# Cumulative sums of the decays: eight scans, or matmuls with triangular matrices

## The edit

The step sizes dt are transposed first and multiplied by A with tokens on partitions. The sums are then matmuls of F32 operands: a matrix of -1 on and above the diagonal gives the sums by tokens (`p_acs`) and by heads (`p_cum`), a matrix of -1 below it gives what follows each token in its chunk (`p_dec`), and a matrix of -1 everywhere gives the chunks' totals on all partitions (`p_last`). The totals no longer go through DRAM; the sums by heads still do. ScalarE takes over copies out of PSUM from VectorE, and several operations stand at other places of their engine's program. `p_cum` and `p_last` use the PSUM banks of unit 6, which now waits for the exponential of the totals (`e_last`). `state` holds the matrices during the prelude. Declarations and renamed waits are cut.

```diff
+        minus_upto, minus_after, minus_all, a_row = (state[:, i * 128:(i + 1) * 128] for i in range(4))
+        chunk_dec = abc[1][:, :, :].rearrange("p h l -> p (h l)").rearrange("p (c h) -> p c h", c=NCH)
         tab_stage = xch[1][:, :, :].rearrange("p a n -> p (a n)").rearrange(
             "p (s k c h) -> p s k c h", s=HSTEPS, k=4, c=NCH)
         by_step = "p c (s h) -> p s c h"
-        e_stage = bc_next[:, 0, :].rearrange("p (s c h) -> p s c h", s=HSTEPS, c=NCH)
-        dts = bc_next[:, 1, :].rearrange("p (c h) -> p c h", c=NCH)
-        acs_t = gb_halves[:, 1, :, :]
+        e_stage = bc_next[:, 1, :].rearrange("p (s c h) -> p s c h", s=HSTEPS, c=NCH)
+        a_tok = gb_halves[:, 1, :, :]
...
+        p_dec = p_dt
+        p_cum = psum[:, 6:8, :].rearrange("p b n -> p (b n)").rearrange("p (c l) -> p c l", c=NCH)
+        p_last = p_cum
...
-            sp.dma_start(hcol[:, 1:2], a_log.rearrange("(h a) -> h a", a=1)).then_inc(sem["small_in"], 16)
+            sp.dma_start(a_row, a_log.partition_broadcast(128)).then_inc(sem["small_in"], 16)
...
-            sp.wait_ge(sem["scan"], NCH)
+            sp.wait_ge(sem["cum"], 1)
             sp.dma_start(acs_d.rearrange("c h l -> h c l"), cum).then_inc(sem["acs_out"], 16)
-            sp.wait_ge(sem["nacs"], 1)
-            sp.dma_start(last_d, acs_t[127:128, :, :].rearrange("p c h -> p (c h)")).then_inc(sem["last_out"], 16)
-            sp.wait_ge(sem["last_out"], 16)
-            sp.dma_start(abc[1][:, :, :].rearrange("p h l -> p (h l)"),
-                         last_d[0, :].partition_broadcast(128)).then_inc(sem["last_in"], 16)
             sp.wait_ge(sem["acs_out"], 16)
-            sp.wait_ge(sem["dtacs_t"], 2)
...
+            pool.memset(state[:, 0:384], -1.0).then_inc(sem["ones"], 1)
+            pool.wait_ge(sem["ones"], 1)
+            pool.affine_select(out=minus_upto, in_=minus_upto, compare_op=ALU.is_ge, fill=0.0, base=0,
+                               pattern=[[1, 128]], channel_multiplier=-1).then_inc(sem["sums_w"], 1)
+            pool.affine_select(out=minus_after, in_=minus_after, compare_op=ALU.is_ge, fill=0.0, base=-1,
+                               pattern=[[-1, 128]], channel_multiplier=1).then_inc(sem["sums_w"], 1)
...
-            act.activation(hcol[:, 2:3], hcol[:, 1:2], ACT.Exp).then_inc(sem["neg_a"], 1)
+            act.activation(a_row, a_row, ACT.Exp).then_inc(sem["neg_a"], 1)
...
             tanh_unit(conv_no(3), PRE_DST[3])
-            act.wait_ge(sem["nacs"], 1)
-            act.activation(tab_stage[:, :, 1, :, :], acs_t.rearrange(by_step, s=HSTEPS), ACT.Exp).then_inc(sem["e_tab"], 1)
+            act.wait_ge(sem["a_tok"], 1)
+            act.wait_ge(sem["p_tap"], 3)
+            act.activation(tab_stage[:, :, 3, :, :], p_dt.rearrange(by_step, s=HSTEPS), ACT.Copy).then_inc(sem["dt_tab"], 1)
+            act.wait_ge(sem["sums"], 1)
+            act.activation(tab_stage[:, :, 0, :, :], p_acs.rearrange(by_step, s=HSTEPS), ACT.Copy, scale=-1.0
+                           ).then_inc(sem["e_tab"], 1)
+            act.activation(tab_stage[:, :, 1, :, :], p_acs.rearrange(by_step, s=HSTEPS), ACT.Exp).then_inc(sem["e_tab"], 1)
+            act.wait_ge(sem["sums"], 2)
+            act.activation(cum, p_cum, ACT.Copy).then_inc(sem["cum"], 1)
+            tanh_unit(conv_no(4), PRE_DST[4])
             pool_tanh(2)
             unit_high(PRE, PRE % 2, False)
             pre_tap0(5)
-            act.wait_ge(sem["decay_in"], 1)
-            act.activation(acs_t, acs_t, ACT.Exp).then_inc(sem["decay"], 1)
-            tanh_unit(conv_no(4), PRE_DST[4])
-            act.activation(e_stage, last_bc.rearrange(by_step, s=HSTEPS), ACT.Exp).then_inc(sem["e_last"], 1)
+            act.wait_ge(sem["sums"], 3)
+            act.activation(chunk_dec, p_dec, ACT.Exp).then_inc(sem["decay"], 1)
+            act.wait_ge(sem["sums"], 4)
+            act.activation(e_stage, p_last.rearrange(by_step, s=HSTEPS), ACT.Exp).then_inc(sem["e_last"], 1)
+            tanh_unit(conv_no(5), PRE_DST[5])
             pre_tap0(6)
-            tanh_unit(conv_no(5), PRE_DST[5])
             tanh_unit(conv_no(6), PRE_DST[6])
             tok_copies(0, 0, 0, 0)
-            act.wait_ge(sem["dtacs_t"], 2)
             decays(0, 0, 0, 0)
...
-            dve.wait_ge(sem["neg_a"], 1)
-            for i in range(2):
-                dve.wait_ge(sem[f"dt_step{i}"], SOFTPLUS_STEPS)
-            dve.tensor_scalar(a_dt.rearrange("p h l -> p (h l)"), soft.rearrange("p h l -> p (h l)"), hcol[:, 2:3], -1.0,
-                              ALU.mult, ALU.mult).then_inc(sem["dt_a"], 1)
-            dve.memset(xdt[:, 0:CHUNK], 1.0).then_inc(sem["dt_a"], 1)
-            dve.wait_ge(sem["dt_a"], 2)
-            for c in range(NCH):
-                dve.tensor_tensor_scan(cum[:, c, :], xdt[:, 0:CHUNK], a_dt[:, c, :], 0.0,
-                                       ALU.mult, ALU.add).then_inc(sem["scan"], 1)
...
             pre_taps(3)
-            dve.wait_ge(sem["dtacs_t"], 2)
-            dve.tensor_copy(acs_t, p_acs).then_inc(sem["nacs"], 1)
-            dve.tensor_copy(dts, p_dt).then_inc(sem["nacs"], 1)
-            dve.wait_ge(sem["nacs"], 2)
-            dve.wait_ge(sem["p_tap"], 3)
-            dve.tensor_copy(tab_stage[:, :, 3, :, :], dts.rearrange(by_step, s=HSTEPS))
-            dve.tensor_scalar(tab_stage[:, :, 0, :, :], acs_t.rearrange(by_step, s=HSTEPS), -1.0, None, ALU.mult
-                              ).then_inc(sem["nacs"], 1)
             pre_silu(3)
+            dve.wait_ge(sem["neg_a"], 1)
+            dve.wait_ge(sem["dt_t"], 1)
+            dve.tensor_tensor(a_tok, p_dt, a_row.unsqueeze(1).to_broadcast([128, NCH, HEADS]), ALU.mult).then_inc(sem["a_tok"], 1)
             pre_taps(4)
-            dve.wait_ge(sem["nacs"], 3)
-            dve.wait_ge(sem["last_in"], 16)
-            dve.wait_ge(sem["e_tab"], 1)
-            dve.tensor_tensor(acs_t, last_bc, p_acs, ALU.subtract).then_inc(sem["decay_in"], 1)
             pre_silu(4)
+            pre_taps(5)
+            dve.wait_ge(sem["dt_tab"], 1)
             dve.wait_ge(sem["decay"], 1)
-            dve.tensor_tensor(tab_stage[:, :, 2, :, :], acs_t.rearrange(by_step, s=HSTEPS),
-                              p_dt.rearrange(by_step, s=HSTEPS), ALU.mult).then_inc(sem["dtdec"], 1)
-            pre_taps(5)
+            dve.tensor_tensor(tab_stage[:, :, 2, :, :], chunk_dec.rearrange(by_step, s=HSTEPS),
+                              tab_stage[:, :, 3, :, :], ALU.mult).then_inc(sem["dtdec"], 1)
             pre_silu(5)
             pre_taps(6)
             pre_silu(6)
...
             unit(4, 0, 4)
-            pe.wait_ge(sem["scan"], NCH)
+
+            def chunk_sums(dst, weights):
+                for i in range(2):
+                    mm = pe.matmul(dst[:, i * NCH // 2:(i + 1) * NCH // 2, :].rearrange("p c h -> p (c h)"), weights,
+                                   a_tok[:, i * NCH // 2:(i + 1) * NCH // 2, :].rearrange("p c h -> p (c h)"),
+                                   start=True, stop=True)
+                mm.then_inc(sem["sums"], 1)
+
+            for i in range(2):
+                pe.wait_ge(sem[f"dt_step{i}"], SOFTPLUS_STEPS)
             for c in range(NCH):
                 mm = pe.transpose(p_dt[:, c, :], soft[:, c, :], ident[:, :])
-            mm.then_inc(sem["dtacs_t"], 1)
+            mm.then_inc(sem["dt_t"], 1)
+            pe.wait_ge(sem["a_tok"], 1)
+            pe.wait_ge(sem["sums_w"], 2)
+            chunk_sums(p_acs, minus_upto)
+            pe.wait_ge(sem["tap0"], conv_no(3) + 1)
             for c in range(NCH):
-                mm = pe.transpose(p_acs[:, c, :], cum[:, c, :], ident[:, :])
-            mm.then_inc(sem["dtacs_t"], 1)
-            for u in range(5, PRE):
-                unit(u, u % 2, u)
+                mm = pe.matmul(p_cum[:, c, :], a_tok[:, c, :], minus_upto, start=True, stop=True)
+            mm.then_inc(sem["sums"], 1)
+            unit(5, 1, 5)
+            pe.wait_ge(sem["dt_tab"], 1)
+            chunk_sums(p_dec, minus_after)
+            pe.wait_ge(sem["cum"], 1)
+            chunk_sums(p_last, minus_all)
+            pe.wait_ge(sem["e_last"], 1)
+            unit(6, 0, 6)
...
-                                pe.wait_ge(sem["nacs"], 2)
+                                pe.wait_ge(sem["e_tab"], 2)
+                                pe.wait_ge(sem["decay"], 1)
```

More of the change, by code:

```diff
@@ L65, in build @@
     acs_d = nc.dram_tensor("acs_scratch", (NCH, HEADS, CHUNK), F32, kind="Internal").ap()
-    last_d = nc.dram_tensor("last_scratch", (1, NCH * HEADS), F32, kind="Internal").ap()
     tabs_d = nc.dram_tensor("tables_scratch", (HSTEPS, 128, 4 * NCH * HH), F32, kind="Internal").ap()
@@ L72, in build @@
         names = (
-            "x_in0 x_in1 unit_in0 unit_in1 cw_in small_in raw_in tab_in0 tab_in1 abc_in0 abc_in1 acs_out last_out last_in tabs_out "
+            "x_in0 x_in1 unit_in0 unit_in1 cw_in small_in raw_in tab_in0 tab_in1 abc_in0 abc_in1 acs_out tabs_out "
```

(11 more changed lines are left out.)

## The program it belongs to

```python
dt = softplus(proj[..., INTER + CONV_DIM:] + dt_bias)         # 1024 tokens x 128 heads
A = -jnp.exp(A_log)
Ac = (A * dt).reshape(Bz, 8, 128, H).transpose(0, 3, 1, 2)    # 8 chunks of 128 tokens
A_cumsum = jnp.cumsum(Ac, axis=-1)
Lmat = jnp.exp(segment_sum(Ac))                               # from differences of A_cumsum
decay_states = jnp.exp(A_cumsum[..., -1:] - A_cumsum)
decay_chunk = jnp.exp(segment_sum(pad(A_cumsum[..., -1])))    # by the chunks' totals
state_decay = jnp.exp(A_cumsum)
```

## Baseline

| | before |
|---|---|
| median of 3 runs | 1936.72 us (1936.59 to 1938.45) |
| the profiled execution | 1939.17 us, span 1937.4 us |
| busy PE, DVE, POOL, ACT | 1840.6, 1455.9, 1208.3, 988.6 us |
| 0 to 100 us: busy PE, DVE, ACT, POOL | 62.0, 76.5, 46.3, 43.0 us |
| 50 to 60 us: busy PE, DVE, ACT, POOL | 2.11, 10.00, 3.63, 9.71 us |
| 80 to 90 us: busy PE, DVE, ACT, POOL | 2.70, 8.08, 3.79, 4.38 us |

### Profiler output for the unedited kernel

How to read it: one execution, slowest core, us unless ns; L and a number is a source line. 1 busy time by engine, 2 the same in 40 slices (tenths; PEclk the granted TensorE clock), 3 DMA queues, 4 the chain that set the end, 5 groups by cost and what they waited for, 6 DMA issues and landing times. The chain is left out here.

```text
span 1937.4 us, 33856 instructions
## 1 busy us (share of the span) xinstructions
PE 1840.6 (95%) x11560; PEld 1419.7 (73%) x11560; DVE 1455.9 (75%) x1751; ACT 988.6 (51%) x2216; POOL 1208.3 (62%) x947
## 2 busy tenths in 40 slices
PE   6599999999999999999999999999999999788996
PEld 5477777777777777777777777777777777566885
DVE  6877787777776776777677777777777777795778
ACT  5365555555555545555555455555555555432431
POOL 3485757667666667666757667666667766743533
PEclk9799999999999999999999999999999999988998
DMA  3322222122212222222222222212222223101211
GB/s 107 116 93 72 86 77 82 70 81 75 78 56 86 77 80 73 77 86 66 82 77 86 66 82 65 93 50 87 77 85 67 77 80 114 51 22 55 79 35 44
DMA packets 55546, 145.80 MB, mean 75 GB/s; under 512 B 11841, under 2 KB 17089, under 8 KB 51266
## 3 DMA queue, kind: packets, MB, share of 16 engines
q1 hardware_dynamic: 55362, 143.46, 22.4%
HBM read 138.03 MB, written 5.25 MB: 74 GB/s over the span
## 5 line engine op out<-in xcount | busy, mean ns | idle before, releaser
L711 DVE SCALAR_TENSOR_TENSOR xch<-psum,cw,xch 128x1023 f32<-128x1023 f32 x180 | 229.8, 1277 | 185.9 <-ACT xch L535 185.9
L557 ACT ACTIVATE abc<-abc,tabs 128x128 f32<-128x128 f32 x1024 | 312.7, 388 | 46.5 <-POOL abc L429 46.5
L964 PE MATMUL psum<-xt_h,unit_wh 128*128 128x512 f32 x656 | 259.8, 396 | 17.4 <-DVE bc L711 10.0
L964 PE MATMUL psum<-xt_h,unit_wl 128*128 128x512 f32 x656 | 258.5, 394 | 0.0
L964 PE MATMUL psum<-xt_l,unit_wh 128*128 128x512 f32 x656 | 258.4, 394 | 0.0
L479 POOL TENSOR_TENSOR xdec<-xtok,tabs 128x512 f32<-128x512 f32 x112 | 130.6, 1166 | 181.9 <-ACT xtok L562 181.9
L483 POOL TENSOR_TENSOR xdt<-xtok,tabs 128x512 f32<-128x512 f32 x128 | 183.8, 1436 | 82.6 <-ACT xtok L562 82.6
L895 DVE TENSOR_TENSOR abc<-abc,gb 128x1024 f32<-128x1024 f32 x128 | 182.6, 1426 | 41.7 <-ACT gb L565 20.4
L964 PE MATMUL psum<-out_wh,zt_h 128*128 128x512 f32 x512 | 213.5, 417 | 0.0
L964 PE MATMUL psum<-gate_wh,xt_h 128*128 128x512 f32 x512 | 212.6, 415 | 0.7 <-ACT gb L565 0.7
L1109 PEld LDWEIGHTS psum<-xdt,abc 128*64 128x64 f32 x4096 | 130.5, 138 | 100.3 <-issue 86.4
(11 more groups left out here) (172 smaller groups left out, 4135.8 us busy)
## 6 DMA issues: line engine op xcount, KB each, us to landing
abc<-acs_scratch SPq DMA_DIRECT2D x128, 512.0 KB, 3.8
unit_raw<-w_unit SPq DMA_DIRECT2D x79, 256.0 KB, 2.6
raw<-w_out SPq DMA_DIRECT2D x16, 1026.0 KB, 6.6
raw<-w_gate SPq DMA_DIRECT2D x16, 1024.0 KB, 4.9
f_raw<-w_unit SPq DMA_DIRECT2D x20, 256.0 KB, 2.6
down_raw<-w_down SPq DMA_DIRECT2D x11, 256.0 KB, 2.8
acc<-x SPq DMA_DIRECT2D x2, 1024.0 KB, 6.7
tables_scratch<-xch SPq DMA_DIRECT2D x1, 2048.0 KB, 10.3
```

The lines of the kernel that those rows point to most:

```text
L557: last = act.activation(abc[c % 2][:, h, :], abc[c % 2][:, h, :], ACT.Exp, bias=tabs[half][:, 0, c, h:h + 1])
L711: dve.scalar_tensor_tensor(dst[:, j:TOK], prod[:, 0:TOK - j], w[:, 3 - j:4 - j], dst[:, j:TOK], ALU.mult, ALU.add).then_inc(sem["tap"], 1)
L964: mm = pe.matmul(dst, a, b, start=(i == 0), stop=(i == n - 1))
```

## Measured

New time over old: 1.0059, so slower.

| | before | after |
|---|---|---|
| median, 4 runs each | 1936.65 us (1936.06 to 1938.45) | 1947.99 us (1947.0 to 1949.54) |
| ratio, 95% interval | | 1.0059 (1.0044 to 1.0074) |
| the profiled execution, its span | 1939.17, 1937.4 us | 1947.0, 1945.3 us |
| first transposition of the loop | 95.74 us | 93.15 us |

The account below looks back on a forecast made before the run. VectorE's program in order was taken to pace the prelude, TensorE the loop behind it. Of some 20 us taken from VectorE, 0 to 2.5 us remain after held-up taps and a new chain: 1935.2 us, range 1930.5 to 1939.5.

Parts of the forecast that it names:

- most likely within 0.2%: Whole kernel: time within 0.2% of before, chance 0.66; faster by over 0.2% 0.22, slower 0.12.
- simply move along: Loop behind the prelude: busiest engine TensorE, should shift with its first transposition, 93.2 to 95.8 us instead of 95.74.
- The prelude's end: Loop's first transposition: forecast at 93.2 to 95.8 us instead of 95.74.
- taps held up beside GpSimd: Unit 3's taps on VectorE, from near 49 us: 7 to 9.5 us while GpSimd works, instead of 3.89.
- a new chain by way of the store and unit 7's load: Prelude: matmuls about 6 us, sums by heads at 67.7 to 70.3, store 3.2 us, then unit 7's load.
- little left of some 20 us: Prelude: of some 20 us taken from VectorE, 0 to 2.5 us remain as gain.
- The sum's last step: Prelude after ScalarE goes on at 76 to 78.5: 18 us more with unit 6, giving 93.2 to 95.8.
- Unit 7's weights: ScalarE in the prelude: cannot go on before unit 7's load, at 76 to 78.5 us instead of 74.44.
- The strongest way to slower: Prelude: GpSimd holds taps up longer or unit 6's wait costs more, ending near 100 us: 1941 us; slower 0.12.

Follow-up runs that it names:

- the two kernels with such a head: Kernel before with 35 transpositions of dt repeated on TensorE ahead of the loop, 1939.96 us; changed kernel with 15 repeats, 1940.04 us.
- the best place: Kernel before with 10 transpositions of dt repeated on TensorE ahead of the loop, head moved by 21 instructions: 1935.46 us, ratio 0.9995.
- the six kernels: Before: unpadded 1936.33 us, with 10 repeated transpositions 1935.46, 21 repeats 1951.55, 35 repeats 1939.96; changed kernel: unpadded 1947.99, with 15 repeats 1940.04.

## Looking back

### Why the prediction was wrong

The prediction was 1935.2 us with a range of 1930.5 to 1939.5, most likely within 0.2%. Measured were 1947.99 us, outside and on the other side.

The main cause: the change made TensorE's program longer ahead of the loop (44 instructions more: 20 pairs of weight load and matmul, and four waits), and that moved the loop's head, its first instruction, to a bad place in the blocks of 16,384 bytes in which TensorE's instructions are fetched. In each of five passes TensorE now runs eight matmuls of the first product and then stops for 1.5 to 2.6 us until the next block is there; the two chunks around each of the five heads take together 13.4 us more in the profiled executions, of which 8.9 us are longer waits. It is shown by the unchanged kernel with 21 transpositions repeated on an idle TensorE ahead of the loop, which move its head as far: 1951.55 us with the same stop, where it took 1936.33 without them, and by 35 repeats, which move the head further: 1939.96 us. The changed kernel with 15 such repeats lost the stop and took 1940.04 us.

The Trainium skill, "Runtime: NRT & Kernel Launch", section "Instruction fetch mechanics", says that instructions are refilled in blocks of 16 KiB, or 256 instructions, that fetching ahead is purely sequential, and that a taken branch to a place outside the blocks at hand stalls until its block is fetched. By that rule the trace agrees: packets of 16,384 bytes, a wait at each head of this loop, whose pass has some 2,830 instructions, and none behind the branches of the feed-forward layer's loop of 202. The same section calls the crossing of a block's border mostly hidden; the measurement differs just behind a branch, where the crossing costs 1.5 to 2.6 us.

Point by point:

- The loop "should simply move along" with the prelude's end. This step failed. It was argued from TensorE being the busiest engine of the loop. But the profile of before already had waits for issue at the loop's heads (4.5 us in five, 1.2 the longest), which no operand explains, and the diff added instructions ahead of that loop on the same engine. No term of the sum stood for that.
- The prelude's end, forecast at 93.2 to 95.8 us where it had been 95.74: measured 93.15. The mechanism was right, taps held up beside GpSimd (7.80 us where 7 to 9.5 were forecast), a new chain by way of the store and unit 7's load, and little left of some 20 us. But 1.6 of the 2.6 us came from the clock granted during unit 0, before the change acts; the change's own part is 0.3 to 1.0 us, counted from the end of softplus (the last work ahead of the change). The sum's last step does not add up: 18 us behind 76 to 78.5 are 94.0 to 96.5. Measured were 18.45 us.
- Unit 7's weights, forecast at 76 to 78.5 us, came at 74.70, of which again 1.6 us is the early clock. The changed kernel with 15 repeats had the late clock, as the kernel before had, and reached 76.66 us here and 95.28 at the loop's first transposition: both inside the forecast.
- The strongest way to slower was named as a longer prelude, ending near 100 us, 1941 us. The prelude got shorter; the loss lies wholly behind it.

Two things stay open: why a head some ten instructions behind a block's border sometimes meets two fetches at once (the two kernels with such a head took some 4.5 us more than the best place in the medians), and why in the changed kernel, wherever its head lay, one tap of VectorE starts some 0.35 us sooner in each pass.

### What to carry to other kernels

This loop, with some 2,830 instructions a pass on TensorE, fetches its head anew at each branch, so the number of instructions ahead of it on that engine is part of the kernel's timing, whatever those instructions do. When a change ahead of a loop costs the same few microseconds in every pass, look at the waits for issue just behind the branch, and repeat a harmless instruction in an idle stretch to move the head: here that was worth 16 us between the best and the worst of the places tried. Compare two versions only with the head at the same place, and over enough runs; and take a stage's gain from where the change first acts, since executions differ by 1.6 us ahead of it.

### What the runs showed of the hardware

- A branch back to a loop's head left TensorE waiting for 0.5 to 1.2 us in the kernel before and after, although some twelve matmuls from ahead of the branch were still to run when it was issued; with two block fetches at once the wait was 2.1 to 2.2 us.
- The branches back to this head lasted 3.3 to 4.9 us in the six kernels; those of a loop of 202 instructions 0.21 to 0.24 us, with no block fetched.
- With the next block's border about 20 instructions behind the head, the stop was 1.5 to 2.9 us in every pass; with the border some 40 instructions behind it, there was none.
- In the kernel after, the two stops of 2.3 and 2.6 us were each followed by 3.4 us in which the granted clock was at 1.2 GHz (0.51 in the stretch), the three of 1.5 to 1.8 us were not; so a long stop costs more than its length. The three waits of 2.1 to 2.2 us for two blocks were followed by the low clock as well.
